# Eleven small tables looked up by matrix products, rounded tables shown in PSUM, and Gram products woven with the first layer

## The chip, the cores and the metric

The kernel runs on one core of one Trainium2 chip. The metric is the device time of one execution in microseconds (us), lower is better. The core has TensorE (matrix products, which read SBUF and write PSUM), VectorE and ScalarE (elementwise work on both), GpSimd (called POOL in the profile, here the issuer of the gathers) and SyncE (SP, which here only issues transfers). Each engine runs its own list of instructions in order, and semaphores tie them together.

## What is computed

The reference is the top of a recommendation model on a batch of 512 samples. Each sample has 26 ids, one for each table of 128 columns, and a dense vector of 128:

```python
e = jnp.stack([tbl_0[ids[:, 0]], ..., tbl_25[ids[:, 25]]], axis=1)   # 512 x 26 x 128
sd = einsum('bfd,bd->bf', e, dense)
ss = einsum('bfd,bgd->bfg', e, e)
z = concatenate([dense, sd, ss[:, iu, ju]], axis=1)                  # pairs f < g
h = concatenate([z, dense], axis=1)
h = maximum(h @ W_top1 + b_top1, 0)      # 607 -> 512
h = maximum(h @ W_top2 + b_top2, 0)      # 512 -> 256
y = h @ W_top3                           # 256 -> 1
```

Eight tables have 1000 rows, nine 1250, eight 12500 and one 125000. All data are float32.

## The kernel before

**Two ways to fetch a row.** For the ten smallest tables (`LOOKUPS`, line 11) the kernel loads the whole table and multiplies it by a one-hot matrix. For the other sixteen fields POOL issues one indirect transfer for each field and tile of 128 samples, 64 in all, each fetching 128 rows (line 277). They go tile by tile, in banks of four fields (`PER_BANK`), each bank with its own semaphore.

**The lookup stage** runs over the ten tables j. SP loads table j and its ids (`load_table`, line 227; two table buffers, so that table j waits for the subtraction of table j-2). A table of 1000 rows is laid out as 8 chunks of 125 rows, one of 1250 rows as 10. ScalarE copies the table to `table_high` in the rounded type fp32r (line 466), and VectorE subtracts that from the table to get the rest, `table_low` (line 584): two inputs in SBUF, one instruction for a whole table. The one-hot matrix of a chunk is one comparison on VectorE (line 577); for the last one or two chunks of a table ScalarE makes it with two instructions instead (lines 491 and 500). TensorE then multiplies high and low parts by the one-hots, 512 columns each, into one PSUM bank (lines 297 and 301): first the chunks whose one-hots VectorE made, high then low, then ScalarE's, high then low. ScalarE copies the result to `resident` (line 474). One-hots have two buffers, so VectorE's for table j wait for the lookup of table j-2. Between lookups TensorE transposes the gathered banks of the first tile (`BANKS_AFTER`, line 32).

**The tiles.** Then follow four tiles of 128 samples. For each, the gathered banks are transposed on TensorE (line 315) and copied into `feats` by ScalarE (banks 0, 1, 3) and VectorE (bank 2), both at line 203, and VectorE places the looked up rows and the dense vector (line 593). TensorE makes 256 small Gram products, one for each group and quarter (line 375); VectorE turns the result (line 610), ScalarE and VectorE pack the pairs (lines 518, 522, 616), TensorE transposes these (line 387), and the layers follow: dense part (350) and pairs (361) of the first layer, second layer (327), score (337). VectorE and ScalarE share the rectifications (513, 626, 506, 599).

**The order on TensorE** is written by hand at the end of its block (lines 403 to 456). The Gram products of tiles 1 and 2 are woven in four parts with the first layer of the tile before (`gram_beside_first_layer`, line 392). Tile 3 differs: the first layer of tile 2 runs first, between the last banks, and the 256 Gram products of tile 3 follow in one go (lines 437 to 447). VectorE and ScalarE have the same order written out, with tile 3 apart (lines 549 to 566 and 658 to 688). SP loads the weights right after the last table (line 247), and VectorE adds the two dense weight blocks before the first Gram turn (line 655).

Of the kernel before, what the change touches and what calls it, by code (L numbers as in the profile page):

```python
# [10 lines left out]
LOOKUPS = 10  # L11
# [34 lines left out]
assert GATHERS == ROW_BANKS * PER_BANK  # L46
TABLE_BUFFERS = 2
SPLIT_BUFFERS = 3
# [19 lines left out]
def dlrm_tower(nc, dense, ids_gathered, ids_looked_up, gathered_tables, lookup_tables, w_pairs, w_dense, w2, columns,  # L68
# [11 lines left out]
    with ctx:  # L80
# [6 lines left out]
        def sem(name):  # L87
# [12 lines left out]
        table_high = [sb(f"table_high{i}", [LOOKUP_PARTS, LOOKUP_CHUNKS * DIM], fp32r)  # L100
                      for i in range(SPLIT_BUFFERS)]
        table_low = [sb(f"table_low{i}", [LOOKUP_PARTS, LOOKUP_CHUNKS * DIM], fp32r)
                      for i in range(SPLIT_BUFFERS)]
# [18 lines left out]
        ident = sb("ident", [128, 128])  # L122

# [15 lines left out]
        lookup_ps = [h1_full_ps[:, c, :] for c in range(2)]  # L139
        second_ps = [h2_ps[:, c, 0:TILE] for c in range(J2)]  # L140
# [9 lines left out]
        table_low_split = sem("table_low_split")  # L150
        dve_one_hot_set = sem("dve_one_hot_set")
# [71 lines left out]
        def _(sp):  # L223
# [16 lines left out]
            for j in range(1, LOOKUPS):  # L240
# [42 lines left out]
        def _(pe):  # L283
            def look_up(j):

# [4 lines left out]
                for chunks in (range(DVE_CHUNKS[j]), range(DVE_CHUNKS[j], CHUNKS_OF[j])):  # L290
                    pe.wait_ge(table_high_split, j + 1)
                    for c in chunks:
# [4 lines left out]
                        nc.tensor.matmul(lookup_ps[j % 2], table_high[j % SPLIT_BUFFERS][:, c * DIM:(c + 1) * DIM],  # L297
                                         one_hot[j % 2][c][:, :], start=(c == 0), stop=False)
                    pe.wait_ge(table_low_split, j + 1)
                    for c in chunks:  # L300
                        last = nc.tensor.matmul(lookup_ps[j % 2],  # L301
                                                table_low[j % SPLIT_BUFFERS][:, c * DIM:(c + 1) * DIM],
                                                one_hot[j % 2][c][:, :], start=False, stop=(c == CHUNKS_OF[j] - 1))
                last.then_inc(looked_up, 1)
# [107 lines left out]

            for j in range(LOOKUPS):
# [18 lines left out]
            for bank in range(EARLY_BANKS):  # L432
                transpose_bank(3, bank)
# [286 lines left out]
```

## Time and profile before

| | us |
|---|---|
| median of 3 runs | 128.12 |
| lowest and highest | 126.30 and 129.44 |
| profiled execution | 126.38 |
| span of its profile | 124.6 |
| TensorE busy in the span | 101.2 |
| VectorE busy | 63.1 |
| ScalarE busy | 55.0 |
| POOL busy (issuing gathers) | 79.1 |

The span runs from the first to the last traced instruction; the rest of the execution's time lies around it. A busy time is a sum over stages with different limits, so it says little by itself: what counts is which wait ends last in each stage. TensorE's matrix products overlap, so the start of one to the start of the next is what one costs in a stream.

### The profile page before, as it was taken

Reading aid. Unit: us, or ns where it says so; the run is one execution under the profiler, and the core shown is the slowest. Engines: PE = TensorE matmul, PEld = TensorE weight load, DVE = VectorE, ACT = ScalarE, POOL = GpSimd, SP = SyncE. Lnnn points to the kernel's source line nnn. Section 1 sums busy time; section 2 is a strip of 40 time slices with the busy share of each in tenths; the row PEclk is TensorE's granted clock in tenths of the full one; section 3 lists DMA queues with packets and bytes.
Section 4 is the critical chain, followed back from the end, with each engine's and each line's share of the span. In section 5 each row is a group of like instructions: output and inputs, shape, how many; then the busy total and the mean of one; then the engine's idle time right before and its main releaser. Section 6 shows DMA issues by size and latency. Waiting matters only on the chain.

```text
span 124.6 us, 3463 instructions
## 1 busy us (share of the span) xinstructions
PE 101.2 (81%) x1506; PEld 85.3 (68%) x1506; DVE 63.1 (51%) x123; ACT 55.0 (44%) x89; POOL 79.1 (63%) x72
## 2 busy tenths in 40 slices
PE   5939999999999999844859993209999979649992
PEld 3527888888888777633749992109898969549890
DVE  2279899989999999200560035400203453113212
ACT  4363799997984994100650108003201632304120
POOL 2188798898899998787787878877777781000000
PEclk9995999999999999996555699955999999995999
DMA  2999988778859895122111212112212120000000
GB/s 54 254 273 279 235 239 220 238 210 235 245 170 264 273 318 197 47 57 57 55 50 47 68 47 61 33 54 55 55 50 61 50 59 22 5 5 0 6 0 0
DMA packets 7027, 14.49 MB, mean 116 GB/s; under 512 B 1825, under 2 KB 2851, under 8 KB 7012
## 3 DMA queue, kind: packets, MB, share of 16 engines
q1 hardware_dynamic: 4820, 9.81, 27.4%
q0 software_dynamic: 2048, 4.20, 12.2%
q10 hardware_dynamic: 144, 0.26, 0.9%
q8 instruction: 12, 0.20, 0.6%
q14 instruction: 3, 0.02, 0.1%
HBM read 14.26 MB, written 0.00 MB: 114 GB/s over the span
## 4 chain that ended last, share of the span: by engine, by line
POOL 50%; PE 25%; issue 14%; DMA 6%; ACT 3%; DVE 1%
POOL rows L277 50%; PE h_ps L327 7%; PE h_full_ps L361 7%; PE gram_ps L375 4%; DMA ids_sb<-in_ids_gathered 4%; PE h_full_ps L350 3%; ACT feats L203 2%; DMA rows<-in_tbl,ids_sb 2%; PE h_ps L337 2%; PE gram_ps L315 2%; PE pairs_ps L387 1%; DVE h_t L599 1%; PE pairs_ps L315 0%; ACT pairs L522 0%; ACT gram_by_sample L518 0%
## 5 line engine op out<-in xcount | busy, mean ns | idle before, releaser
L277 POOL DMA_INDIRECT rows<-in_tbl,ids_sb x64 | 78.3, 1223 | 23.2 <-issue 19.2
L577 DVE TENSOR_SCALAR one_hot<-lookup_ids,row_number 125x512 fp32r<-125x512 int32 x69 | 28.7, 483 | 4.5 <-DMA lookup_ids<-in_ids_looked_up 3.6
L297 PE MATMUL h_full_ps<-one_hot,table_high 125*128 125x512 f32 x84 | 24.2, 415 | 0.0
L301 PE MATMUL h_full_ps<-one_hot,table_low 125*128 125x512 f32 x84 | 23.0, 399 | 0.0
L375 PE MATMUL gram_ps<-feats 128*32 128x27 f32 x1024 | 13.6, 200 | 7.3 <-issue 5.5
L301 PEld LDWEIGHTS h_full_ps<-one_hot,table_low 125*128 125x128 f32 x84 | 16.3, 195 | 3.8
L297 PEld LDWEIGHTS h_full_ps<-one_hot,table_high 125*128 125x128 f32 x84 | 15.8, 195 | 3.8 <-ACT resident L474 0.7
L375 PEld LDWEIGHTS gram_ps<-feats 128*32 128x32 f32 x1024 | 11.7, 115 | 9.8 <-issue 7.4
L610 DVE STREAM_TRANSPOSE gram_by_sample<-gram_ps 128x416 f32<-128x416 f32 (+1 forms) x8 | 4.6, 612 | 24.2 <-PE gram_ps L375 24.2
L203 ACT COPY feats<-pairs_ps 128x512 f32<-128x512 f32 x8 | 8.5, 1058 | 14.9 <-PE pairs_ps L315 14.9
L466 ACT CAST table_high<-table 125x1024 fp32r<-125x1024 f32 (+1 forms) x10 | 10.9, 1092 | 6.9 <-DMA table<-in_tbl 6.9
L315 PE MATMUL gram_ps<-ident,rows 128*128 128x128 f32 x32 | 6.3, 331 | 9.4 <-DMA rows<-in_tbl,ids_sb 9.4
L361 PE MATMUL h_full_ps<-pairs_t,w_pairs_sb 117*128 117x128 f32 x96 | 13.6, 294 | 0.1
L584 DVE TENSOR_TENSOR table_low<-table,table_high 125x1024 fp32r<-125x1024 f32 (+1 forms) x10 | 12.7, 1267 | 1.0 <-ACT table_high L466 0.9
L361 PEld LDWEIGHTS h_full_ps<-pairs_t,w_pairs_sb 117*128 117x128 f32 x96 | 12.3, 205 | 0.6 <-issue 0.4
L315 PEld LDWEIGHTS gram_ps<-ident,rows 128*128 128x128 f32 x32 | 4.7, 171 | 10.4 <-issue 10.2
L491 ACT ACTIVATE distance<-lookup_ids,minus_row_number 125x512 f32<-125x512 int32 x15 | 10.4, 728 | 2.5 <-DMA lookup_ids<-in_ids_looked_up 2.5
L327 PE MATMUL h_ps<-h_t,w_sb 128*128 128x128 f32 x64 | 10.8, 339 | 0.0
L327 PEld LDWEIGHTS h_ps<-h_t,w_sb 128*128 128x128 f32 x64 | 10.4, 253 | 0.0
L513 ACT ACTIVATE h_t<-h_full_ps,columns_sb 128x128 f32<-128x128 f32 x8 | 2.5, 363 | 15.1 <-PE h_full_ps L361 15.1
L500 ACT ACTIVATE one_hot<-distance 125x512 fp32r<-125x512 f32 x15 | 8.9, 628 | 0.4
L203 ACT COPY feats<-gram_ps 128x512 f32<-128x512 f32 x4 | 4.2, 1042 | 10.1 <-PE gram_ps L315 10.1
(39 smaller groups left out, 72.2 us busy)
## 6 DMA issues: line engine op xcount, KB each, us to landing
table<-in_tbl SPq DMA_DIRECT2D x8, 448.0 KB
lookup_ids<-in_ids_looked_up SPq DMA_DIRECT2D x9, 256.0 KB, 4.7
table<-in_tbl SPq DMA_DIRECT2D x2, 560.0 KB
rows<-in_tbl,ids_sb POOLq DMA_INDIRECT x64, 3.0
w_pairs_sb<-in_w_pairs SPq DMA_DIRECT2D x1, 702.0 KB
w_sb<-in_W_top SPq DMA_DIRECT2D x1, 512.0 KB
w_dense_sb<-in_w_dense SPq DMA_DIRECT2D x1, 512.0 KB
table<-in_tbl SPq DMA_DIRECT2D x8, 52.0 KB
```

What stands on the lines that cost most here:

```text
L203: return engine_copy(by_slot(bank * PER_BANK, n), samples_apart(bank_ps[bank][:, 0:n, :]))
L277: nc.gpsimd.indirect_dma_start(out=rows[t][:, slot, :], out_offset=None, in_=gathered_tables[slot], in_offset=bass.IndirectOffsetOnAxis(ap ...
L297: nc.tensor.matmul(lookup_ps[j % 2], table_high[j % SPLIT_BUFFERS][:, c * DIM:(c + 1) * DIM], one_hot[j % 2][c][:, :], start=(c == 0), sto ...
L301: last = nc.tensor.matmul(lookup_ps[j % 2], table_low[j % SPLIT_BUFFERS][:, c * DIM:(c + 1) * DIM], one_hot[j % 2][c][:, :], start=False, ...
L315: last = nc.tensor.transpose(bank_ps[bank][:, slot % PER_BANK, :], rows[t][:, slot, :], ident[:, :])
L327: last = nc.tensor.matmul(second_ps[c], w2_sb[:, k, c * 128:(c + 1) * 128], h1_t[:, k, :], start=(k == 0), stop=(k == J1 - 1))
L361: last = nc.tensor.matmul(h1_ps[:, half, j % H1, :], w_pairs_sb[:, k, j * 128:(j + 1) * 128], pairs_t[:, k, :], start=False, stop=(k == PA ...
L375: last = nc.tensor.matmul(gram_ps[SLOTS * s:SLOTS * (s + 1), i, 0:FEATS], feats[:, i, s, :], feats[:, i, s, 0:FEATS], start=True, stop=Tru ...
L466: nc.scalar.copy(table_high[j % SPLIT_BUFFERS][:, 0:columns], table[j % TABLE_BUFFERS][:, 0:columns]).then_inc(table_high_split, 1)
L491: nc.scalar.activation(distance[n][:, :], lookup_ids[0:LOOKUP_PARTS, j, :], ACT.Abs, bias=row_number_column(minus_row_number, j, c)).then_ ...
L577: nc.vector.tensor_scalar(one_hot[j % 2][c][:, :], lookup_ids[0:LOOKUP_PARTS, j, :], row_number_column(row_number, j, c), None, ALU.is_equ ...
L584: nc.vector.tensor_tensor(table_low[j % SPLIT_BUFFERS][:, 0:columns], table[j % TABLE_BUFFERS][:, 0:columns], table_high[j % SPLIT_BUFFERS ...
```

## The change

`LOOKUPS` goes from 10 to 11: a third table of 1250 rows is looked up, and a field with its four gathers drops out. Fifteen gathered fields make three banks of four and one of three.

TensorE now multiplies the rounded table by a rounded identity (`show_high`), 512 columns at a time, so that the rounded table also stands in PSUM, in one of three banks. VectorE subtracts from that copy, in two or three pieces a table, each with one input in SBUF and one in PSUM. The show of table j+1 is issued after the first chunks of table j. There are three table buffers and two of the low part. The weights are loaded when nine of the eleven lookups are done, and the dense weight blocks are added in the first tile's round.

The Gram products of all of tiles 1 to 3 are woven with the first layer before, and all engines run the four tiles in one uniform loop.

```diff
-LOOKUPS = 10
+LOOKUPS = 11
-TABLE_BUFFERS = 2
-SPLIT_BUFFERS = 3
+TABLE_BUFFERS = 3
+HIGH_BUFFERS = 3
+LOW_BUFFERS = 2
+SHOWN = 512
...
+        high_ps = [h2_ps[:, 0, :], h2_ps[:, 1, :], pairs_ps[:, 0, :]]
...
+        def shown_columns(j):
+            columns = CHUNKS_OF[j] * DIM
+            return [(first, min(first + SHOWN, columns)) for first in range(0, columns, SHOWN)]
...
+            sp.wait_ge(looked_up, LOOKUPS - 2)
             sp.dma_start(w_pairs_sb[:, :, :],
...
+            def show_high(j):
+                pe.wait_ge(table_high_split, j + 1)
+                if j > 0:
+                    pe.wait_ge(table_low_split, j)
+                for piece, (first, end) in enumerate(shown_columns(j)):
+                    if piece == 2:
+                        pe.wait_ge(act_bank_copied, 1)
+                    last = nc.tensor.matmul(high_ps[piece][:, 0:end - first], ident_rounded[:, :],
+                                            table_high[j % HIGH_BUFFERS][:, first:end], start=True, stop=True)
+                last.then_inc(high_shown, 1)
...
+                    if chunks[0] == 0 and j + 1 < LOOKUPS:
+                        show_high(j + 1)
...
             gram_beside_first_layer(2)
-            for bank in range(EARLY_BANKS):
+            for bank in range(ROW_BANKS):
                 transpose_bank(3, bank)
             second_layer(1)
             turn_pairs(2)
             score(1)
-            first_layer_of_dense(2, 0)
-            transpose_bank(3, 2)
-            first_layer_of_pairs(2, 0, range(PAIR_TILES))
-            first_layer_of_dense(2, 1)
-            first_layer_of_pairs(2, 1, range(PAIR_TILES - 1))
-            transpose_bank(3, 3)
-            first_layer_of_pairs(2, 1, range(PAIR_TILES - 1, PAIR_TILES))
-
-            features_in_place(3)
-            for part in range(GRAM_PARTS):
-                gram(3, part)
+
+            gram_beside_first_layer(3)
             second_layer(2)
...
+            act.wait_ge(ident_set, 1)
+            nc.scalar.copy(ident_rounded[:, :], ident[0:LOOKUP_PARTS, :]).then_inc(ident_rounded_set, 1)
             set_distance(0)
...
             def split_table_low(j):
                 dve.wait_ge(table_high_split, j + 1)
-                columns = CHUNKS_OF[j] * DIM
-                nc.vector.tensor_tensor(table_low[j % SPLIT_BUFFERS][:, 0:columns],
-                                        table[j % TABLE_BUFFERS][:, 0:columns],
-                                        table_high[j % SPLIT_BUFFERS][:, 0:columns], ALU.subtract).then_inc(table_low_split, 1)
+                dve.wait_ge(high_shown, j + 1)
+                for piece, (first, end) in enumerate(shown_columns(j)):
+                    last = nc.vector.tensor_tensor(table_low[j % LOW_BUFFERS][:, first:end],
+                                                   table[j % TABLE_BUFFERS][:, first:end],
+                                                   high_ps[piece][0:LOOKUP_PARTS, 0:end - first], ALU.subtract)
+                last.then_inc(table_low_split, 1)
...
-            dve.wait_ge(lookup_copied, LOOKUPS)
-            dve.wait_ge(weights_loaded, WEIGHT_LOADS)
-            nc.vector.tensor_tensor(w_dense2_sb[:, 0, :], w_dense2_sb[:, 0, :], w_dense2_sb[:, 1, :],
-                                    ALU.add).then_inc(w_dense_summed, 1)
-
-            for t in range(TILES - 2):
+            for t in range(TILES):
                 turn_gram(t)
                 if t > 0:
                     rectify_first(t - 1)
                 pack_pairs(t)
-                place_resident(t + 1)
-                copy_transposed_bank(t + 1, 2)
-                if t > 0:
+                if t + 1 < TILES:
+                    place_resident(t + 1)
+                    copy_transposed_bank(t + 1, 2)
+                if t == 0:
+                    dve.wait_ge(weights_loaded, WEIGHT_LOADS)
+                    nc.vector.tensor_tensor(w_dense2_sb[:, 0, :], w_dense2_sb[:, 0, :], w_dense2_sb[:, 1, :],
+                                            ALU.add).then_inc(w_dense_summed, 1)
+                else:
                     rectify_second(t - 1)
                 copy_turned_pairs(t)
...
```

## Rows read from the trace of the kernel before

**Rows 1.** The page's chain that ended last: shares of the span by engine.

```profile
POOL 50%; PE 25%; issue 14%; DMA 6%; ACT 3%; DVE 1%
```

**Rows 2.** The same chain in order of time: start us, us, what.

```profile
81.74 2.50 DMA rows<-in_tbl,ids_sb
```

**Rows 3.** Windows: us, busy us and count of each engine, granted clock, DMA share, GB/s.

```profile
8.90:51.40 42.50, 42.49 (x187) 33.94 (x185) 39.83 (x75) 33.15 (x50) 35.79 (x23) 0.96 0.80 233
...
65.40:74.90 9.50, 9.50 (x290) 8.80 (x291) 1.15 (x2) 0.79 (x3) 7.06 (x9) 0.73 0.20 54
...
89.10:97.10 8.00, 7.87 (x294) 7.15 (x292) 1.43 (x3) 0.63 (x2) 6.03 (x7) 1.00 0.20 53
```

**Rows 4.** Timeline of TensorE in the lookups: start us, us, what, idle before.

```profile
37.04 0.62 PE L301 MATMUL h_full_ps<-one_hot,table_low 125*128 125x512 f32 x2
...
37.49 0.60 PE L315 MATMUL gram_ps<-ident,rows 128*128 128x128 f32 x4
```

**Rows 5.** Timeline of VectorE and POOL in the lookups.

```profile
24.79 1.21 DVE L584 TENSOR_TENSOR table_low<-table,table_high 125x1024 fp32r<-125x1024 f32 x1
24.90 1.92 POOL L277 DMA_INDIRECT rows<-in_tbl,ids_sb  x1 [0.30 <-issue]
...
26.38 3.07 DVE L577 TENSOR_SCALAR one_hot<-lookup_ids,row_number 125x512 fp32r<-125x512 int32 x7 [0.37 <-PE h_full_ps L301]
...
33.78 1.21 DVE L584 TENSOR_TENSOR table_low<-table,table_high 125x1024 fp32r<-125x1024 f32 x1
...
34.58 3.31 POOL L277 DMA_INDIRECT rows<-in_tbl,ids_sb  x1 [0.30 <-issue]
34.91 2.85 DVE L577 TENSOR_SCALAR one_hot<-lookup_ids,row_number 125x512 fp32r<-125x512 int32 x7
...
37.69 1.21 DVE L584 TENSOR_TENSOR table_low<-table,table_high 125x1024 fp32r<-125x1024 f32 x1
```

**Rows 6.** Window of the gathers alone, first to 24th: us, POOL busy (count), clock, DMA.

```profile
5.67:50.13 44.46, 37.45 (x23) 0.96 0.84 241
```

**Rows 7.** Timeline after the lookups, TensorE, VectorE and POOL.

```profile
51.95 1.52 PE L375 MATMUL gram_ps<-feats 128*32 128x27 f32 x126 [0.56 <-DVE feats L649]
...
59.13 1.15 DVE L610 STREAM_TRANSPOSE gram_by_sample<-gram_ps 128x416 f32<-128x416 f32 x2 [5.93 <-PE gram_ps L375]
...
65.40 1.13 PE L375 MATMUL gram_ps<-feats 128*32 128x27 f32 x64 [0.47 <-ACT feats L203]
...
73.37 1.15 DVE L610 STREAM_TRANSPOSE gram_by_sample<-gram_ps 128x416 f32<-128x416 f32 x2 [8.11 <-PE gram_ps L375]
...
89.12 0.26 PE L375 MATMUL gram_ps<-feats 128*32 128x27 f32 x6
...
95.34 1.15 DVE L610 STREAM_TRANSPOSE gram_by_sample<-gram_ps 128x416 f32<-128x416 f32 x2 [5.52 <-PE gram_ps L375]
...
99.28 1.48 DVE L593 COPY feats<-resident 128x1408 f32<-128x1408 f32 x1
...
102.22 0.94 POOL L277 DMA_INDIRECT rows<-in_tbl,ids_sb  x1 [0.30 <-issue]
...
106.97 1.69 PE L375 MATMUL gram_ps<-feats 128*32 128x27 f32 x176 [0.66 <-ACT feats L203]
110.72 0.88 PE L375 MATMUL gram_ps<-feats 128*32 128x27 f32 x80 [2.06 <-issue]
...
111.64 1.15 DVE L610 STREAM_TRANSPOSE gram_by_sample<-gram_ps 128x416 f32<-128x416 f32 x2 [4.68 <-PE gram_ps L375]
...
122.86 0.28 DVE L605 COPY y<-h_ps 1x128 f32<-1x128 f32 x1 [0.78 <-PE h_ps L337]
```

**Rows 8.** Groups by line and form on VectorE: busy us, mean ns of one, idle before.

```profile
L203 DVE COPY feats<-gram_ps 128x512 f32<-128x512 f32 x4 | 4.2, 1044 | 1.6 <-PE gram_ps L315 1.6
...
L599 DVE TENSOR_SCALAR h_t<-h_ps,columns_sb 128x128 f32<-128x128 f32 x4 | 1.4, 341 | 11.4 <-PE h_ps L327 11.4
...
L655 DVE TENSOR_TENSOR w_dense_sb<-w_dense_sb 128x512 f32<-128x512 f32 x1 | 0.7, 693 | 0.7 <-issue 0.7
```

More of the change, by code:

```diff
@@ L99, in dlrm_tower @@
         table = [sb(f"table{i}", [LOOKUP_PARTS, LOOKUP_CHUNKS * DIM]) for i in range(TABLE_BUFFERS)]
[L100 to L103, printed above, removed]
+        table_high = [sb(f"table_high{i}", [LOOKUP_PARTS, LOOKUP_CHUNKS * DIM], fp32r) for i in range(HIGH_BUFFERS)]
+        table_low = [sb(f"table_low{i}", [LOOKUP_PARTS, LOOKUP_CHUNKS * DIM], fp32r) for i in range(LOW_BUFFERS)]
         one_hot = [[sb(f"one_hot{i}_{c}", [LOOKUP_PARTS, BATCH], fp32r) for c in range(LOOKUP_CHUNKS)]
@@ L122, in dlrm_tower @@
         ident = sb("ident", [128, 128])
+        ident_rounded = sb("ident_rounded", [LOOKUP_PARTS, 128], fp32r)
         h2_ps = pb("h2_ps", [128, 2, 512])
@@ L150, in dlrm_tower @@
         table_low_split = sem("table_low_split")
+        ident_rounded_set = sem("ident_rounded_set")
+        high_shown = sem("high_shown")
         dve_one_hot_set = sem("dve_one_hot_set")
@@ L296, in look_up @@
                             pe.wait_ge(act_one_hot_set, ACT_CHUNKS_BEFORE[j] + c - DVE_CHUNKS[j] + 1)
-                        nc.tensor.matmul(lookup_ps[j % 2], table_high[j % SPLIT_BUFFERS][:, c * DIM:(c + 1) * DIM],
+                        nc.tensor.matmul(lookup_ps[j % 2], table_high[j % HIGH_BUFFERS][:, c * DIM:(c + 1) * DIM],
                                          one_hot[j % 2][c][:, :], start=(c == 0), stop=False)
@@ L301, in look_up @@
                         last = nc.tensor.matmul(lookup_ps[j % 2],
-                                                table_low[j % SPLIT_BUFFERS][:, c * DIM:(c + 1) * DIM],
+                                                table_low[j % LOW_BUFFERS][:, c * DIM:(c + 1) * DIM],
                                                 one_hot[j % 2][c][:, :], start=False, stop=(c == CHUNKS_OF[j] - 1))
+                    if chunks[0] == 0 and j + 1 < LOOKUPS:
+                        show_high(j + 1)
                 last.then_inc(looked_up, 1)
@@ L411, in _ @@
             last.then_inc(dense_transposed, 1)
+            pe.wait_ge(ident_rounded_set, 1)
+            show_high(0)
             for j in range(LOOKUPS):
@@ L461, in split_table_high @@
                 act.wait_ge(table_loaded[j % TABLE_BUFFERS], (j // TABLE_BUFFERS + 1) * 32)
-                if j >= SPLIT_BUFFERS:
-                    act.wait_ge(looked_up, j - SPLIT_BUFFERS + 1)
+                if j >= HIGH_BUFFERS:
+                    act.wait_ge(looked_up, j - HIGH_BUFFERS + 1)
                 columns = CHUNKS_OF[j] * DIM
-                nc.scalar.copy(table_high[j % SPLIT_BUFFERS][:, 0:columns], table[j % TABLE_BUFFERS][:, 0:columns]
+                nc.scalar.copy(table_high[j % HIGH_BUFFERS][:, 0:columns], table[j % TABLE_BUFFERS][:, 0:columns]
                                ).then_inc(table_high_split, 1)
@@ L548, in _ @@
                     copy_transposed_bank(0, BANKS_AFTER[j])
-            for t in range(TILES - 1):
+            for t in range(TILES):
+                followed = t + 1 < TILES
                 if t > 0:
                     rectify_first(t - 1)
-                copy_transposed_bank(t + 1, 0)
+                if followed:
+                    copy_transposed_bank(t + 1, 0)
                 pack_pairs(t)
-                copy_transposed_bank(t + 1, 1)
-                if t < TILES - 2:
+                if followed:
+                    copy_transposed_bank(t + 1, 1)
                     copy_transposed_bank(t + 1, 3)
@@ L651, in _ @@
                                   ).then_inc(resident_placed, 1)
-            dve.wait_ge(lookup_copied, LOOKUPS)
-            dve.wait_ge(weights_loaded, WEIGHT_LOADS)
-            nc.vector.tensor_tensor(w_dense2_sb[:, 0, :], w_dense2_sb[:, 0, :], w_dense2_sb[:, 1, :],
-                                    ALU.add).then_inc(w_dense_summed, 1)
-            for t in range(TILES - 2):
+            for t in range(TILES):
                 turn_gram(t)
```

20 lines of the change are left out of this document (removed).

## The prediction

> **What bounds the kernel now.** I read the chain of waits first. Half of it is one line, the gathers that POOL issues one after another [rows 1], and it runs through them until a gather for the third tile lands at 84.24 and TensorE can go on [rows 2]. So in this execution the end is set by how early the 64 gathers get out, and from 84.2 us on by the work that follows. Then I read the table of windows. From 8.90 to 51.40 us, the stretch of the lookups, TensorE is busy 42.49 of 42.50 us [rows 3]: that stage, taken by itself, is TensorE's. A busy TensorE is only a modelled one, so I checked starts: two matmuls start 0.45 us before the next group, 0.226 us each, with nothing between [rows 4]. In the same stretch VectorE runs almost without a gap: a subtraction every 1.13 us (33.78 to 34.91) and seven one-hots in 2.78 us (34.91 to 37.69), 0.397 each [rows 5].
>
> What the gathers suffer is in the same rows. Undisturbed, one takes 0.94 us. In the lookups 23 of them took 44.46 us, 1.93 from start to start [rows 6]; the other 41, from 50.13 to 103.16, took 1.29 each [rows 6, 7]. Two things hold them up. The one at 24.90 started just after a subtraction (24.79 to 26.00), no one-hot ran before 26.38, and yet it ended at 26.82: the subtraction held it. The ones at 34.58 (3.31 us) and 38.19 (4.00 us, not shown, the same pattern) sat out a whole stream of one-hots: the first ended at 37.89, just after the stream [rows 5].
>
> The profiled execution has 126.38 us round a span of 124.65, so 1.74 lie outside. It stands 1.4% under the median of the runs, 128.12.
>
> **The lookup stage.** The eleventh table has ten chunks: 20 matmuls more. Showing the rounded tables adds two matmuls for each of the eight small tables and three for each of the three large, 25. Together 45 x 0.227 = 10.2 us, on an engine without a gap [rows 3, 4], so they all stand on the path. The first show falls in a stretch at half clock (8.90 to 51.40 has 0.96 on average), 0.4 more. Gathered banks lose one of sixteen transposes, nothing that counts. The lookups end at 51.4 + 10.6 = 62.0.
>
> This holds if VectorE keeps up. Its subtraction now reads PSUM, in pieces of 512 columns. No row shows that. Below, a piece costs what the SBUF form costs in a stream, 0.57 (half of 1.13); above, 1.04, a PSUM copy of 512 columns with a scattered output [rows 8]. I take 0.65, near the 512-column subtraction of 0.69 alone [rows 8], since a following instruction hides part. A table of eight chunks then costs VectorE 2 x 0.65 + 6.5 x 0.397 = 3.9 us, against 18 x 0.227 = 4.1 on TensorE. At 1.04 it is 4.7, VectorE leads by 0.6 for each table, and the lookups end some 5 us later, less the start: 3 to 4 us. The new wait of VectorE (for the show) keeps the next one-hots behind it; the show is issued before the remaining chunks of the table before it, which with the six or seven high products give TensorE 1.8 to 2.5 us of work, more than the 1.3 of the subtraction. Bounds for the stage: 61 to 66.
>
> TensorE's new wait (for ScalarE's rounding, before a show) keeps those remaining chunks and the next bank behind it, and VectorE's subtraction waits for them; ScalarE rounds a table two tables ahead in its order, so I price the wait at nothing, and at ScalarE's 1.0 for a rounding if it slips once. ScalarE's cast of the identity lies before the ids land, and costs nothing. A third table buffer lets a load start one table earlier; the loads were off TensorE's path, so I give no gain. The weights now stand on SP's queue behind the tenth lookup, about 10 us before the stage ends; nothing but the output is queued behind them, and the first product that wants them comes 14 us after the stage. The sum of the dense weights moves on VectorE behind the second tile's bank, in time by some 0.5; if that cover goes it costs at most its own 0.69 [rows 8].
>
> **After the lookups**, from row to row, with the gathers assumed in time [rows 7]:
> - end of lookups to the first Gram turn (51.4 to 59.13): 7.7, unchanged, with its idle stretches.
> - turn to second Gram (59.13 to 65.40): 6.3 before. TensorE waited for a landing in it and ScalarE then copied 512 columns; now the rows are there and the bank has three slots. VectorE sets it: place 12 slots and one bank copy. 5.3.
> - second Gram to turn (65.40 to 73.37): 8.0, kept. The granted clock is 0.73 in this stretch, between half and full [rows 3]; at full the third took 6.2. Bounds 6.2 to 8.5.
> - turn to third Gram (73.37 to 89.12): 15.7, nearly all gathers. Without them VectorE's order counts, as it shows after the third turn: placing starts 3.94 after it (95.34 to 99.28), lasts 1.48, with twelve slots 1.6, then the bank copy 1.04 and the rectification 0.34 [rows 7, 8]; the score's four matmuls are some 0.5 (estimate). 7.3.
> - third Gram to turn (89.12 to 95.34): 6.2.
> - turn to fourth Gram (95.34 to 106.97): 11.6 before, since the first layer and the last two banks came ahead of it. Woven, it is like the one above: 7.4.
> - fourth Gram to turn: 4.7 before, 2.06 of it idle with nothing the profile shows as cause. Woven as the third was, which had no such hole: 6.2.
> - turn to the last copy (111.64 to 123.14): 11.5. Now 1.6 of pair products stand before the second layer, and no half clock if TensorE stays busy: 12.0. Then 1.5 to the end of the span.
>
> Sum: 62.0 + 7.7 + 5.3 + 8.0 + 7.3 + 6.2 + 7.4 + 6.2 + 12.0 + 1.5 = 123.6, plus 1.74: 125.3 us. The change trades about 12 us of waiting and order for 10.6 of lookup.
>
> **Are the gathers in time?** The last must be transposed 2.6 us after the third turn, at about 99 (62.0 + 7.7 + 5.3 + 8.0 + 7.3 + 6.2 + 2.6 = 99.1). With 2.5 to land [rows 2] its issue starts by 96.6. Gathers after the stage take 1.29, so 27 can be left at 62.0: 32 or 33 of the 60 must start in the 56.3 us of the stage, 1.73 each. With the subtraction no longer holding any, I expect what those started in one-hots showed: about 0.45 of hold beside 1.24, 1.69 each, 33. It is just enough. Each gather fewer costs 1.29.
>
> The Trainium skill, "SBUF — State Buffer", section "Who interferes with whom", states two things that part here: a VectorE instruction with two SBUF inputs contends with GpSimd's reads, and descriptor generation needs the write side, so that a tensor_tensor does not stall it (marked as inferred). The gather at 24.90 agrees with the first. By the second the PSUM operand would free nothing, which is rival 1.
>
> **Rivals.**
> 1. The gathers gain nothing and stay at 1.93: 29 by 62.0, four short. 30 left x 1.29 + 2.5 = 103.2, 4 us late: 129.4 us. For it: one-hots hold gathers too. Against: the gather at 24.90. Chance 0.17.
> 2. Slower: freed from the subtraction, each gather writes into the next stream of one-hots and sits it out, as at 34.58, about one for each of the last six tables. The stage then starts 25 to 27: 33 to 35 left x 1.29 + 2.5 = 107 to 109.6, 8 to 10 us late: 133 to 136. It decides from 28 gathers or fewer by the end of the lookups (over 130.7). For it: three of the last five gathers there (34.58, 38.19 and 44.69, of which the first stands in rows 5). Against: a gather that resumes at a stream's end has its next one inside a subtraction that is now 0.2 longer and doesn't hold it. Chance 0.15.
> 3. VectorE becomes the bound at 1.04 a piece: 3 to 4 us, 128.5 to 129. Chance 0.1.
> 4. Better: a warm second Gram (1.8 less) and a shorter first one, whose idle stretches move with the instructions before it: 122 to 123.5. Chance 0.18.
>
> The forecast has 0.4, its own range 123.7 to 127. Measured times of this kernel spread by some 2%, so that is what a comparison can tell. Faster by over 2% means below 125.6: half of the forecast, nearly all of rival 4, and some for executions like the slower two of the three shown, which the gathers' chance delays and the new order would not: 0.44. Slower (over 130.7): rival 2 and a tail of 1: 0.16. The rest, 0.40, is within 2%. The range reaches to the good case and over rivals 1 and 3: 121.3 to 130.
>
> **What would show it.** Right: TensorE full from 9 to 62 us; shows at 0.45 to 0.7 a table; no gather held through a subtraction and 32 or more started by the end of the lookups; TensorE's waits for landings gone or under 1 us each; chain with TensorE and the copies in front of POOL. Wrong: VectorE gapless and TensorE with holes in the lookups (rival 3), or gathers still half of the chain and a wait before the last bank (rivals 1, 2); a lookup stage that ends before 60 or after 64 breaks the first sum, and turns to Gram over 8 us break the second.

## The result, and the profile after

The changed kernel took 119.52 us (median of 4 runs, 118.42 to 119.72), the kernel before beside it 127.21 (4 runs, 125.87 to 129.44): a ratio of 0.946, 95% interval 0.936 to 0.956, so 5.4% faster. Here and below a ratio is taken from the fast runs of both kernels alone (a run over 1.5% above the fastest of its kernel is left out), so it is not the quotient of the medians. The prediction, 125.3 with a range from 121.3 to 130, had the direction, was 5.8 us too high, and its range did not reach down to the result. The profiled execution has 119.56 us round a span of 117.83.

From the profile of the changed kernel, the busy time of the engines, the chain by engine, and three groups:

```profile
PE 105.5 (89%) x1547; PEld 89.5 (76%) x1547; DVE 68.2 (58%) x146; ACT 58.2 (49%) x96; POOL 65.9 (56%) x68
...
PE 77%; DVE 8%; DMA 6%; ACT 3%; issue 2%; SPq 1%; DVEq 0%
...
L285 POOL DMA_INDIRECT rows<-in_tbl,ids_sb x60 | 65.0, 1084 | 22.8 <-issue 18.0 <-DMA ids_sb<-in_ids_gathered 4.8
...
L597 DVE TENSOR_TENSOR table_low<-table,h_ps 125x512 fp32r<-125x512 f32 x22 | 14.1, 681 | 5.2 <-PE h_ps L299 4.6
...
L299 PE MATMUL h_ps<-table_high,ident_rounded 125*128 125x512 f32 x22 | 7.5, 422 | 0.0
```

POOL, half of the chain in [rows 1], is gone from it; TensorE holds 77%. Next the stages in the table of windows (columns as in [rows 3]): the lookups, then by turns the stretch up to a Gram turn (VectorE's turning of the Gram result) and the stretch up to the next Gram. The last two rows are the tail, from the last Gram turn to the last copy, of the kernel before and then of the changed one.

```profile
9.00:61.30 52.30, 52.25 (x232) 42.49 (x232) 45.64 (x99) 37.65 (x57) 40.88 (x38) 0.97 0.96 228
61.30:67.20 5.90, 3.84 (x258) 3.32 (x259) 0.36 (x1) 0.58 (x1) 4.52 (x5) 0.93 0.23 58
67.20:72.33 5.13, 3.50 (x19) 3.12 (x18) 3.99 (x6) 3.70 (x6) 3.94 (x4) 0.75 0.15 42
72.33:79.73 7.40, 7.39 (x277) 6.66 (x278) 0.61 (x3) 0.62 (x2) 5.84 (x6) 0.77 0.23 58
79.73:86.43 6.70, 5.58 (x50) 5.29 (x51) 4.89 (x9) 3.80 (x7) 5.18 (x6) 1.00 0.16 42
86.43:92.54 6.11, 6.10 (x281) 5.47 (x279) 0.28 (x1) 0.62 (x2) 2.44 (x3) 1.00 0.18 46
92.54:99.12 6.58, 5.63 (x50) 5.32 (x51) 4.74 (x9) 3.83 (x7) 0.00 (x0) 1.00 0.01 2
99.12:105.03 5.91, 5.90 (x281) 5.35 (x279) 0.28 (x1) 0.62 (x2) 0.00 (x0) 1.00 0.02 6
...
111.64:123.14 11.50, 10.65 (x75) 9.74 (x75) 3.63 (x10) 2.74 (x7) 0.00 (x0) 0.85 0.01 3
105.03:116.32 11.29, 10.43 (x87) 9.53 (x87) 4.15 (x12) 2.74 (x7) 0.00 (x0) 1.00 0.01 2
```

The boundaries are the starts of the Gram products and of the turns; those of before are in [rows 7]. Stage by stage, in us:

| stage | before | predicted | after |
|---|---|---|---|
| end of lookups | 51.4 | 62.0 | 61.3 |
| to first Gram turn | 7.7 | 7.7 | 5.9 |
| to second Gram | 6.3 | 5.3 | 5.1 |
| to second turn | 8.0 | 8.0 | 7.4 |
| to third Gram | 15.7 | 7.3 | 6.7 |
| to third turn | 6.2 | 6.2 | 6.1 |
| to fourth Gram | 11.6 | 7.4 | 6.6 |
| to fourth turn | 4.7 | 6.2 | 5.9 |
| to the last copy | 11.5 | 12.0 | 11.3 |
| to end of span | 1.5 | 1.5 | 1.5 |

The lookups cost 9.9 us more, and everything behind them 16.7 less (73.2 to 56.5). Of these, 9.0 lie in the stretch to the third Gram, where before waited 8.0 us for two landings (TensorE's timeline of before):

```profile
78.60 0.63 PE L315 MATMUL gram_ps<-ident,rows 128*128 128x128 f32 x4 [2.85 <-DMA rows<-in_tbl,ids_sb]
84.38 1.09 PE L315 MATMUL gram_ps<-ident,rows 128*128 128x128 f32 x4 [5.15 <-DMA rows<-in_tbl,ids_sb]
```

Another 5.0 lie in the stretch to the fourth Gram, where before ran the first layer of tile 2 while the last gathers came. That layer now stands among the Gram products, so the fair comparison is from the third turn to the fourth: 16.3 before, 12.5 after.

The gathers, by the window from the first to the 39th and last one started before the lookups ended (us; POOL's busy time; clock; DMA), beside [rows 6]:

```profile
6.47:60.22 53.75, 42.17 (x39) 0.97 0.98 233
```

53.75 over 38 intervals is 1.41 us from start to start, where before had 1.93. The timelines of VectorE and of POOL show the difference, beside [rows 5]:

```profile
46.08 1.28 DVE L597 TENSOR_TENSOR table_low<-table,h_ps 125x512 fp32r<-125x512 f32 x2 [0.32 <-PE pairs_ps L299]
47.29 0.41 DVE L597 TENSOR_TENSOR table_low<-table,pairs_ps 125x256 fp32r<-125x256 f32 x1
47.62 1.79 DVE L589 TENSOR_SCALAR one_hot<-lookup_ids,row_number 125x512 fp32r<-125x512 int32 x4
...
45.79 0.94 POOL L285 DMA_INDIRECT rows<-in_tbl,ids_sb  x1 [0.30 <-issue]
47.04 0.94 POOL L285 DMA_INDIRECT rows<-in_tbl,ids_sb  x1 [0.30 <-issue]
48.29 1.25 POOL L285 DMA_INDIRECT rows<-in_tbl,ids_sb  x1 [0.30 <-issue]
```

Two gathers cross the subtraction in their undisturbed 0.94 us, and the one in the one-hots takes 1.25. No gather before the lookups' end sits out a stream in this execution; the longest, 1.70, overlaps VectorE's copy of the looked up rows at 57.90. In two later executions of the same kernel (e5 and e12 below) one gather each began in a stream of one-hots and sat out the rest of it, 3.15 and 2.46 us, at 1.46 and 1.45 from start to start.

After the lookups, from the timeline:

```profile
61.81 3.00 PE L395 MATMUL gram_ps<-feats 128*32 128x27 f32 x203 [0.56 <-DVE feats L663]
...
66.13 0.81 PE L395 MATMUL gram_ps<-feats 128*32 128x27 f32 x53 [1.33 <-issue]
...
83.53 1.49 DVE L607 COPY feats<-resident 128x1536 f32<-128x1536 f32 x1
...
84.88 1.01 DVE L206 COPY feats<-gram_ps 128x512 f32<-128x512 f32 x1
85.74 0.32 DVE L613 TENSOR_SCALAR h_t<-h_ps,columns_sb 128x128 f32<-128x128 f32 x1
...
88.54 0.94 POOL L285 DMA_INDIRECT rows<-in_tbl,ids_sb  x1 [0.30 <-issue]
...
94.74 0.93 PE L335 MATMUL gram_ps<-ident,rows 128*128 128x128 f32 x7
```

The last gather starts at 88.54, and TensorE takes up its bank at 94.74 without a wait; at the 2.50 to land of [rows 2] that leaves some 3.7 us to spare.

### The profile page after: what moved, and what is told of

The parts are those of the page before. It is cut to its first block, busy times and chain, and to the rows that moved or that the text cites. A ratio compares the mean times of both kernels' runs of the same rounds, so it can differ in the third digit from the quotient of the medians.

```text
span 117.8 us, 3601 instructions
## 1 busy us (share of the span) xinstructions
PE 105.5 (89%) x1547; PEld 89.5 (76%) x1547; DVE 68.2 (58%) x146; ACT 58.2 (49%) x96; POOL 65.9 (56%) x68
## 4 chain that ended last, share of the span: by engine, by line
PE 77%; DVE 8%; DMA 6%; ACT 3%; issue 2%; SPq 1%; DVEq 0%
PE h_full_ps L315 19%; PE h_full_ps L319 18%; PE h_full_ps L381 11%; PE gram_ps L395 11%; DMA dense_rows<-in_dense 6%; PE h_ps L299 5%; PE h_full_ps L370 4%; DVE feats L607 4%; PE h_ps L347 3%; ACT feats L206 3%; PE pairs_ps L335 3%; DVE feats L206 2%; PE h_ps L357 2%; DVE pairs L630 1%; PE gram_ps L430 1%
## 5 line engine op out<-in xcount | busy, mean ns | idle before, releaser
L285 POOL DMA_INDIRECT rows<-in_tbl,ids_sb x60 | 65.0, 1084 | 22.8 <-issue 18.0
L589 DVE TENSOR_SCALAR one_hot<-lookup_ids,row_number 125x512 fp32r<-125x512 int32 x77 | 31.9, 483 | 4.4 <-DMA lookup_ids<-in_ids_looked_up 4.4
L319 PE MATMUL h_full_ps<-one_hot,table_low 125*128 125x512 f32 x94 | 25.0, 391 | 0.0
L315 PEld LDWEIGHTS h_full_ps<-one_hot,table_high 125*128 125x128 f32 x94 | 17.8, 194 | 3.8
L479 ACT CAST table_high<-table 125x1024 fp32r<-125x1024 f32 (+1 forms) x11 | 12.2, 1112 | 10.6 <-DMA table<-in_tbl 9.3
L597 DVE TENSOR_TENSOR table_low<-table,h_ps 125x512 fp32r<-125x512 f32 x22 | 14.1, 681 | 5.2 <-PE h_ps L299 4.6
L487 ACT COPY resident<-h_full_ps 128x512 f32<-128x512 f32 x11 | 6.4, 579 | 4.7 <-DVE feats L663 4.4
L347 PE MATMUL h_ps<-h_t,w_sb 128*128 128x128 f32 x64 | 7.9, 277 | 0.0
L347 PEld LDWEIGHTS h_ps<-h_t,w_sb 128*128 128x128 f32 x64 | 7.6, 192 | 0.0
L299 PE MATMUL h_ps<-table_high,ident_rounded 125*128 125x512 f32 x22 | 7.5, 422 | 0.0
L425 PE MATMUL h_ps<-ones 128*1 128x128 f32 x26 | 4.8, 368 | 1.3 <-POOL ones L274 1.3
```

The costliest lines, as they stand in the source:

```text
L285: nc.gpsimd.indirect_dma_start(out=rows[t][:, slot, :], out_offset=None, in_=gathered_tables[slot], in_offset=bass.IndirectOffsetOnAxis(ap ...
L299: last = nc.tensor.matmul(high_ps[piece][:, 0:end - first], ident_rounded[:, :], table_high[j % HIGH_BUFFERS][:, first:end], start=True, s ...
L315: nc.tensor.matmul(lookup_ps[j % 2], table_high[j % HIGH_BUFFERS][:, c * DIM:(c + 1) * DIM], one_hot[j % 2][c][:, :], start=(c == 0), stop ...
L319: last = nc.tensor.matmul(lookup_ps[j % 2], table_low[j % LOW_BUFFERS][:, c * DIM:(c + 1) * DIM], one_hot[j % 2][c][:, :], start=False, st ...
L347: last = nc.tensor.matmul(second_ps[c], w2_sb[:, k, c * 128:(c + 1) * 128], h1_t[:, k, :], start=(k == 0), stop=(k == J1 - 1))
L479: nc.scalar.copy(table_high[j % HIGH_BUFFERS][:, 0:columns], table[j % TABLE_BUFFERS][:, 0:columns]).then_inc(table_high_split, 1)
```

## The experiments

The experiments ran on three chips. The kernel before took on them 123.88 (121.97 to 126.35, 7 runs), 129.84 (126.12 to 132.43, 19 runs) and 126.46 (122.24 to 128.86, 11 runs), so its own level moves by 5%; the changed kernel took 119.29 and 119.16 on the second and third and was not run beside the others on the first. Gather intervals below are start to start up to the lookups' end, from one profiled execution each.

**e1_show_only.** Before, with the shows, the PSUM operand and the buffers of the change; ten tables, 64 gathers and the old order of the tiles.

```diff
+TABLE_BUFFERS = 3
+HIGH_BUFFERS = 3
+LOW_BUFFERS = 2
...
+                    if chunks[0] == 0 and j + 1 < LOOKUPS:
+                        show_high(j + 1)
...
+                dve.wait_ge(high_shown, j + 1)
...
+                                                   high_ps[piece][0:LOOKUP_PARTS, 0:end - first], ALU.subtract)
```

> The kernel before (10 tables, 64 gathers, its own order after the lookups) with the shows, the PSUM operand and the new buffers alone. Theory A (the PSUM operand frees the gathers; the end is the later of TensorE's chain and the last gather's): 23 products fewer than in the changed kernel, so the lookups end at 61.3 - 23 x 0.228 = 56.1 us; 1.40 us for each gather in them as there, 28 or 29 left, the last one lands at 94 to 95 instead of 104.7; then the chain of before (copy 1.05, Gram 4.7, 13 to the end): span 114, time 115 to 117, faster than both kernels. Theory B (the operand changes nothing for the gathers, the woven order made the time): lookups 5 us longer and gathers at 1.9, time 127 to 131.

Measured: 118.81 us (118.35 to 119.12), ratio 0.967 [0.959, 0.975] to this chip's before, the lowest of the three. The lookups end at 55.7 with 36 gathers started, 1.41 us apart. All four runs are below all seven of before. Theory A had the gathers and was 2 us low in time: the fourth Gram has an idle stretch of 1.95 us in it (shown at the end), and the second layer behind it took 3.68 us (103.87), before's slow figure. The gathers, by the window from the first to the 36th:

```profile
6.05:55.42 49.37, 38.69 (x35) 0.97 0.98 233
```

This part alone is about as fast as the whole change, which e11 and e12 below compare on one chip.

**e2_weave_only.** Before, with the uniform woven order on TensorE, ScalarE and VectorE (the sum of the dense weights moves with it) and nothing else.

```diff
-            first_layer_of_dense(2, 0)
-            transpose_bank(3, 2)
...
-            for part in range(GRAM_PARTS):
-                gram(3, part)
+
+            gram_beside_first_layer(3)
```

> The kernel before with the woven, uniform order alone (10 tables, 64 gathers, subtraction in SBUF as before). Theory A: the last gather lands near 105 as before, and now the second layer, the pairs and the score stand between its bank and the Gram: Gram 4 starts near 109, then 5.7 + 12.8: 127 to 130, same or up to 2% slower than before. Theory B (the order made the time): 4 to 5% faster, 121 to 122.

Measured: 128.15 us (127.47 to 129.83), ratio 1.042 [1.029, 1.054]: 4% slower, all four runs above all seven of before, as theory A had it. From the timeline, the last gather, the wait for it, and the second layer after it; then two windows, of that wait and of what follows:

```profile
101.67 0.94 POOL L277 DMA_INDIRECT rows<-in_tbl,ids_sb  x1 [0.30 <-issue]
104.31 1.09 PE L315 MATMUL gram_ps<-ident,rows 128*128 128x128 f32 x4 [5.15 <-DMA rows<-in_tbl,ids_sb]
105.19 3.37 PE L327 MATMUL h_ps<-h_t,w_sb 128*128 128x128 f32 x16
```

```profile
99.16:104.31 5.15, 0.00 (x1) 0.04 (x1) 1.31 (x2) 0.01 (x1) 2.84 (x3) 0.71 0.13 38
104.31:108.40 4.09, 4.09 (x21) 4.09 (x22) 0.00 (x0) 1.41 (x2) 0.00 (x0) 0.53 0.02 4
```

The gathers are no better (1.86), and the woven order puts the second layer, the pairs and the score between the last bank and its Gram, where the old order had the first layer of tile 2 to fill the wait. TensorE, idle for 5.15 us, then works at a granted clock of 0.53, that is nearly all of it at the lower of its two levels (1.2 and 2.4 GHz): the second layer takes 3.37 us instead of 1.95 (after, 95.51).

**e3_subtract_sbuf.** The changed kernel, shows and waits kept, but the subtraction in pieces reads the rounded table from SBUF.

```diff
-                                                   high_ps[piece][0:LOOKUP_PARTS, 0:end - first], ALU.subtract)
+                                                   table_high[j % HIGH_BUFFERS][:, first:end], ALU.subtract)
```

> The changed kernel whose subtraction reads the rounded table in SBUF instead of PSUM, piece by piece; the shows still run and are waited for, so TensorE's work is the same. Theory A: gathers started in a subtraction are held again, 1.8 to 1.93 us each in the lookups, some 29 to 31 started by 61 us, the last lands at 99 to 103, and the end moves to 123 to 127. Theory B (third table buffer, VectorE's waits and the order freed the gathers, not the operand): 119.5 as the changed kernel, gathers 1.40 each.

Measured: 123.06 us, spread widely (118.92 to 125.53), with no ratio from it; its lowest is as low as the changed kernel's, which was not run beside it, so e3 shows no cost in time by itself. The profiled execution (124.52) has 34 gathers by the end of the lookups at 61.1, 1.63 apart, between the two theories, and the fourth Gram at 103.8 instead of 99.1.

**e7_subtract_sbuf_one.** The same with one instruction for a whole table, as before has it.

```diff
-                for piece, (first, end) in enumerate(shown_columns(j)):
...
+                nc.vector.tensor_tensor(table_low[j % LOW_BUFFERS][:, 0:columns], table[j % TABLE_BUFFERS][:, 0:columns],
+                                        table_high[j % HIGH_BUFFERS][:, 0:columns], ALU.subtract).then_inc(table_low_split, 1)
```

> The changed kernel whose subtraction reads SBUF in one instruction of a whole table, as before the change; shows kept and waited for. Theory A1 (a gather is held until the end of the subtraction instruction that it meets, so the hold is as long as the instruction): 1.75 to 1.95 us each in the lookups against 1.61 in pieces and 1.40 from PSUM, last gather begun at 98 to 102, time 124 to 129. Theory A2 (the pieces don't matter; what is left of the gain in the run with pieces comes from VectorE waiting for shows): 1.55 to 1.65, time as in that run, 121 to 125.

Measured: 126.3 us (122.3 to 127.96), against 119.29 (118.03 to 120.83) for the changed kernel on the same chip, every run above every run. 32 gathers by 60.8, 1.75 apart, as theory A1 had it. The gather windows of e3 and then of e7 are to be read beside the 53.75 us with x39 above (e3 counts the gather that starts at its end, e7 does not: 33 and 31 intervals); TensorE's work and its granted clock in the window, 0.97, are the same in all three:

```profile
6.43:60.26 53.83, 43.78 (x34) 0.97 0.86 226
```

```profile
6.33:60.48 54.15, 44.70 (x31) 0.97 0.83 223
```

And from e7's timeline:

```profile
40.95 1.23 DVE L597 TENSOR_TENSOR table_low<-table,table_high 125x1024 fp32r<-125x1024 f32 x1
42.09 3.26 DVE L589 TENSOR_SCALAR one_hot<-lookup_ids,row_number 125x512 fp32r<-125x512 int32 x8
...
41.47 4.00 POOL L285 DMA_INDIRECT rows<-in_tbl,ids_sb  x1 [0.30 <-issue]
```

These rows show what [rows 5] showed in part: the gather at 41.47 begins inside the subtraction (to 42.18), isn't done by its end, meets the one-hots, and ends at 45.47, 0.12 after their end at 45.35. So a subtraction with both inputs in SBUF costs a gather twice: the rest of the subtraction, and at worst the stream into which it delivers the gather.

This does not rest on one row. Sorted by what VectorE was doing when a gather of the lookups began, the timelines give: begun in a subtraction with both inputs in SBUF (before, e2, e3, e7, e8, e10), 55 gathers of 1.97 us on average, 3 of them under 1.0 and 24 over 1.8. Begun in a subtraction with one input in PSUM (the eight other profiled executions), 81 gathers of 0.98, 69 under 1.0 and none over 1.69. In the three kernels that differ in the operand and the cut alone: 0.96 (11 gathers, changed kernel), 1.58 (11, e3), 2.06 (10, e7). Gathers begun in one-hots differ little, 1.35 (84) and 1.25 (150). Four of the 150 did sit out the rest of their stream (2.24 to 3.15 us: one in e5, two in e11, one in e12), so the one-hots can hold a gather by themselves, if seldom.

The Trainium skill, "SBUF — State Buffer", section "Who interferes with whom", says that a VectorE instruction with two SBUF inputs contends with GpSimd's reads, and that one with at most one doesn't unless it is in a two-port mode. For the subtraction the runs agree on both: 1.97 us with two SBUF inputs, 0.98 with one. For the one-hots, with one SBUF input and gathers of 1.25, no run here shows which mode they are in. The section's other sentence, that a tensor_tensor doesn't stall descriptor generation (marked there as inferred), doesn't hold here: with nothing changed but where one input lies, and in e7 the cut, the gathers go from 1.41 to 1.63 and 1.75.

**e8_before_pieces.** Before, with its SBUF subtraction in pieces of 512 columns.

```diff
+                for first in range(0, columns, 512):
+                    end = min(first + 512, columns)
...
+                                                   table_high[j % SPLIT_BUFFERS][:, first:end], ALU.subtract)
```

> The kernel before with its subtraction cut into pieces of 512 columns, both inputs still in SBUF, nothing else. Theory A1: the hold is halved, 1.6 to 1.75 us each in the lookups instead of 1.90, three gathers more by 51 us, last gather begun 3 to 4 us earlier and the time 2 to 3% less than before. Theory A2: 1.85 to 1.95 and the time of before.

Measured: 128.82 us (124.64 to 131.61, 10 runs) against 129.84: before's time, with overlapping spreads. The gathers of the profiled execution are 2.17 apart. Theory A1 fails: cutting the subtraction shows no gain by itself, and that e3 did better than e7 can't be put down to it.

**e10_before_idle_shows.** Before, with 22 show products into PSUM that no instruction reads; VectorE waits for none of them.

```diff
+                    nc.tensor.matmul(high_ps[piece][:, 0:end - first], ident_rounded[:, :],
+                                     table_high[j % SPLIT_BUFFERS][:, first:end], start=True, stop=True)
...
+                    if chunks[0] == 0 and j + 1 < LOOKUPS:
+                        show_high(j + 1)
```

> The kernel before with the 22 shows added on TensorE that nobody reads; the subtraction reads SBUF in one instruction as before, and waits for nothing new. TensorE's stage grows to some 56 us. Theory P (part of the gathers' gain comes from TensorE being slower, so that VectorE waits and its stream of one-hots has gaps): 1.6 to 1.75 us for each gather in the lookups, last gather begun near 101, time 0 to 2% under before. Theory N (only the operand in PSUM or the third table buffer frees them): 1.85 to 2.0, last gather begun at 104 to 107, time 2 to 4% over before.

Measured: 125.74 us (124.19 to 128.09), ratio 1.012 [0.980, 1.043]: not told apart from before. The gathers are 1.77 apart, 28 by 54.7; their window (27 intervals), and VectorE's groups in the lookups, 9 to 54 us:

```profile
5.79:53.51 47.72, 39.49 (x27) 1.00 0.84 230
...
L595 DVE TENSOR_SCALAR one_hot<-lookup_ids,row_number 125x512 fp32r<-125x512 int32 x63 | 26.1, 485 | 2.4 <-PE h_full_ps L313 2.4
L602 DVE TENSOR_TENSOR table_low<-table,table_high 125x1024 fp32r<-125x1024 f32 (+1 forms) x10 | 12.7, 1272 | 0.9 <-ACT table_high L482 0.9
```

A longer TensorE stage makes VectorE wait for TensorE before its one-hots, 2.4 us instead of before's 0.9, and gathers may go through in these gaps. So the fall from 1.93 to 1.41 may have two parts: 0.16 that appears here, without the operand, and the last 0.15 to 0.35 with the operand in PSUM (1.63, 1.75 and 1.77 with it in SBUF, 1.41 to 1.48 in the eight executions profiled with it in PSUM). The first part is not shown: the three kernels with before's lookups and no shows gave 1.86, 1.93 and 2.17, one execution each. The second is borne out by the times of e7 and by the gathers sorted above. The third table buffer by itself wasn't tried; e3 and e7 have it, and it doesn't keep their gathers at 1.41.

**e4_ten_tables.** The changed kernel with ten tables, hence shows and woven order, 64 gathers.

```diff
-LOOKUPS = 11
+LOOKUPS = 10
```

> The changed kernel with 10 tables and 64 gathers. Theory A: the lookups end 5.2 us earlier (56.1), but four more gathers at 1.27 and fewer hidden in the lookups put the last landing at 94 to 95, some 4 us later than TensorE wants it: the two cancel, 118 to 120, no change from the changed kernel, with a wait for the last bank in the trace. Theory B (TensorE's chain alone sets the end): 5.2 us less, 114 to 115.

Measured: 121.15 us (120.33 to 122.92), ratio 0.984 [0.973, 0.996]. The gathers are 1.42 apart, but the last starts at 91.6, and TensorE's timeline has:

```profile
94.86 1.09 PE L335 MATMUL gram_ps<-ident,rows 128*128 128x128 f32 x4 [3.92 <-DMA rows<-in_tbl,ids_sb]
95.75 3.62 PE L347 MATMUL h_ps<-h_t,w_sb 128*128 128x128 f32 x16
```

The pattern of e2 again, smaller: 3.9 us of waiting, then a second layer of 3.62 us at a granted clock of 0.50. Theory A, which had 118 to 120, is a little low. Beside e1 on the same chip the woven order, with the later loading of the weights that e1 leaves out, costs 2.3 us (121.15 against 118.81). That is what the eleventh table buys back: it lengthens the lookups by 5 us and takes four gathers off the end. The changed kernel was not run beside this one, so what it gains on e4 is not shown by a comparison on one chip.

**e6_ten_late_banks.** e4 with banks 2 and 3 of the last tile transposed later, so that the second layer, the pairs and the score fill the wait.

```diff
             second_layer(1)
             turn_pairs(2)
+            transpose_bank(3, 2)
             score(1)
+            transpose_bank(3, 3)
```

> Ten tables with shows and the woven order, but for the last tile the banks 2 and 3 are transposed after the second layer, the pairs and (bank 3) the score of the tiles before, and copied after the rectifications, so that TensorE has work while the last gathers land. If the end is the later of TensorE's chain and the last gather's, the run with ten tables (119.3 us span, last gather begun at 91.6, fourth Gram at 100.3) loses the 4 us between the last landing (94.2) and the Gram: Gram 4 near 96, span 114 to 116, time 116 to 117.5, 2 to 3% under the changed kernel. If TensorE alone sets the end: no change from the run with ten tables, 120 to 121.

Measured: 118.58 us (115.85 to 121.05, 6 runs), ratio 0.922 [0.907, 0.936] to this chip's before, the highest of the three; the changed kernel beside it 119.29 (118.03 to 120.83). The wait for the landing is 1.03 us, and the fourth Gram begins at 97.6 instead of the 96 hoped for, after another 1.10 for the copy; the time lies above the 116 to 117.5 of the expectation.

**e9_ten_filled.** e6, with the first half of tile 2's first layer moved ahead of the last Gram, and the transposes of the dense rows behind the first lookup.

```diff
+            transpose_bank(3, 2)
...
+            first_layer_of_dense(2, 0)
+            transpose_bank(3, 3)
+            first_layer_of_pairs(2, 0, range(PAIR_TILES))
+
+            features_in_place(3)
+            gram(3, 0)
+            gram(3, 1)
```

> The run with ten tables and late banks, and two more moves on TensorE: the dense part and the pairs of the third tile's first half layer come before the last Gram (so that they fill the 1.0 us wait for the last landing and the 1.1 us wait for its copy), and the four transposes of the dense rows come after the first lookup instead of before it. If the end is the later of TensorE's chain and the last gather's: some 1.7 less at the last Gram and 0.5 to 0.9 less at the start, 114 to 117, 1 to 2% under the run with late banks and 2 to 4% under the changed kernel. If not: 117 to 119.

Measured: 118.04 us (117.18 to 119.86, 6 runs), ratio 0.957 [0.944, 0.971]; the changed kernel on the same chip 119.16, e1 118.3. The 114 to 117 of the expectation was missed. The first show came only 0.25 earlier than in e6 (8.84 and 9.09) and the lookups ended no earlier (56.2 and 56.0), and what the filling gained ahead of the fourth Gram was given back inside it, by an idle stretch (TensorE's timeline):

```profile
100.99 0.45 PE L395 MATMUL gram_ps<-feats 128*32 128x27 f32 x31 [1.56 <-issue]
```

About 1% under the changed kernel, with overlapping spreads: not shown to be better.

**e5_changed_again, e12_changed_third, e11_show_again.** The changed kernel twice more and e1 once more, unaltered, beside the others.

> The changed kernel itself, run beside the others of this call so that they compare on one chip. 118 to 120, 1.40 us for each gather in the lookups.

> The changed kernel again on this chip, for comparison with the run of the shows alone and the one with ten tables and filled waits: 118.5 to 120.

> The run with the shows alone (ten tables, the order of before) again, beside the changed kernel on one chip: 118 to 119.5. If the eleventh table and the woven order pay beside the shows, the changed kernel is at least 2% faster; if they only cancel, the two are within 1%.

Measured: 119.29 (118.03 to 120.83), 119.16 (117.6 to 120.49; ratio 0.967 [0.951, 0.983]) and 118.3 (116.58 to 121.23; ratio 0.954 [0.914, 0.993]). The changed kernel holds its level within 0.4 us in three sets of runs (119.52, 119.29, 119.16), the last two on different chips; the ratio moves because before does. And e1 with e11 says that the eleventh table and the woven order together bring nothing measurable once the shows are there: e11 and e12 stand 0.9 us apart on one chip, inside the spread of either.

## Why the prediction was wrong in size

**The lookup stage** was right in its mechanism: 45 more products gave 61.3 against 62.0. The third show of a large table has 256 columns and costs half (50.38 to 50.50), which the sum priced at a whole one, 0.3 in all. A PSUM piece of 512 columns takes 0.68 us alone and 0.60 from start to start (two from 46.08 to 47.29), against the 0.65 taken; VectorE waits 4.6 us in all for the shows, so it isn't the bound. The show costs 0.46 for two products, and TensorE has no gap. Rival 3 falls.

**The step that failed** is the sum of the stages after the lookups, 61.6 predicted against 56.5. Its mis-sized terms:
- To the first Gram turn, 7.7 "unchanged, with its idle stretches": 5.9, or 1.8 of the 5.8. Before had two stretches, of 1.86 and 1.55 us; the changed kernel has one of 1.33. Its repeats have one of 1.20 and one of 1.41, so this was no luck of one execution. They were known to move with the instructions ahead (rival 4 says so), yet the likeliest case took them over whole. TensorE in the first Gram of before, beside 66.13 above:

```profile
55.33 1.91 PE L375 MATMUL gram_ps<-feats 128*32 128x27 f32 x128 [1.86 <-issue]
...
58.78 0.31 PE L375 MATMUL gram_ps<-feats 128*32 128x27 f32 x2 [1.55 <-issue]
```

- The steps of VectorE were taken at their full durations where the path sees start to start. Placing has 1.35 (83.53 to 84.88) for the 1.6, the bank copy 0.86 (84.88 to 85.74) for the 1.04. That makes 0.4 in each of the stretches to the third and the fourth Gram, which came out at 6.7 and 6.6 for 7.3 and 7.4. Of the score, taken whole at 0.5, only 0.23 stands ahead of the Gram (86.20 to 86.43). The terms that the prediction names for its 7.3 add up to 7.4.
- The second Gram at 8.0 "kept": 7.4, at a granted clock of 0.77 instead of 0.73. This one is a matter of the execution: in e5 the stretch took 7.4 again, in e12, at full clock (1.00), 6.2.
- "Turn to the last copy" at 12.0: 11.3. The 1.6 us of pair products came as said, but the second layer behind them took 2.02 us for before's 3.68, with TensorE at full clock, 1.00 in the tail against 0.85 before. The text had "no half clock" in it and priced it too low. Before, then after:

```profile
111.53 3.68 PE L327 MATMUL h_ps<-h_t,w_sb 128*128 128x128 f32 x16
...
106.36 2.02 PE L347 MATMUL h_ps<-h_t,w_sb 128*128 128x128 f32 x16
```

- The small rest is 0.7 in the lookups and some tenths at each remaining turn.

Rival 4 named two of these terms, the first and the second Gram, and priced them at 1.8 to 3.3 together; they gave 2.4. The other 3.4 are terms that no case of the prediction put lower, every one of them too dear, so no case came below 122 and the range ended at 121.3. The signs that the prediction set for itself came out right (stage end, gathers, waits, chain, no stretch from turn to Gram over 8 us): they could catch a sum after the lookups that was too low, not one too high.

**The gathers.** "1.69 each, 33, just enough" was wrong by as much as its bounds were wide: 1.41 and 39. The sum had them in time, so the time doesn't hang on it; the chances do. 0.32 lay on gathers that come late (rivals 1 and 2), and there were 3.7 us to spare. The estimate gave every gather the hold of those that began in one-hots in the trace of before. In the changed kernel only 19 of 39 began there, at 1.22 us each; 11 began in a subtraction, at 0.96, and most of the others between instructions, at 0.94. The prediction's own argument against rival 2, that the next gather falls into a subtraction that doesn't hold it, had this turn of events, and didn't carry it into the price. Rival 1 needed e3 and e7 to have the gathers of the changed kernel; they don't. Rival 2's holds over a whole stream come with the SBUF operand (41.47 in e7); with the operand in PSUM none of 81 gathers begun in a subtraction had one, and four of 150 begun in the one-hots themselves.

**The reading of what bounds it** held: the waits for gathers are gone, the chain is TensorE's, and the woven order pays only with gathers in time (e2 against e4 and the change). The trade "12 us of waiting and order for 10.6 of lookup" was 16.7 for 9.9, where the 16.7 also hold idle stretches and clock (2.4 in the first and the second Gram). What it missed is that two of the three parts cancel: the shows with their operand and buffers reach the same time alone.

## What to carry to other kernels

Where an engine that issues indirect transfers shares the stage with VectorE, look for instructions with two SBUF inputs and try moving one input to PSUM, even at the price of a product that only copies, as it paid here; then see whether the transfers still bound anything before buying them off with more work. Fill the place in front of a late landing with independent work, and don't tidy that order away while the landing is late. When a stage is summed from rows of a trace, take start to start along the path instead of durations, and price idle stretches without a cause as a range.

## What was unexpected of the hardware

The longest idle stretches with no cause in the profile inside the Gram products sit at the same product in repeats of a kernel, and elsewhere in a changed one: 53 products before the end of the first Gram in the three profiles of the changed kernel (1.33, 1.20 and 1.41 us), and 107 before the end of the fourth in both of e1, whose rows are, from e1 and e11:

```profile
102.83 1.11 PE L394 MATMUL gram_ps<-feats 128*32 128x27 f32 x107 [1.95 <-issue]
```

```profile
103.35 1.11 PE L394 MATMUL gram_ps<-feats 128*32 128x27 f32 x107 [2.28 <-issue]
```

It isn't without exception: e12 has one more, 1.07 us in the third Gram (86.30), which the other two profiles of the changed kernel don't show. Before has 2.06 in the fourth Gram, with 80 left [rows 7]; the changed kernel has none there. One packet of the instruction queue lies shortly ahead of the stretch in the changed kernel and in e1, but most of that queue's 12 packets have no idle time near them, so what makes it stays open.
